# Mask products ahead of the query-key products in the score banks

**Profiler page.** How to read it: one execution, slowest core, us unless ns; L and a number is a source line. 1 busy time by engine, 2 the same in 40 slices (tenths; PEclk the granted TensorE clock), 3 DMA queues, 4 the chain that set the end, 5 groups by cost and what they waited for, 6 DMA issues and landing times.

```text
span 942.4 us, 15361 instructions
## 1 busy us (share of the span) xinstructions
PE 719.6 (76%) x5279; PEld 537.3 (57%) x5287; DVE 595.5 (63%) x1787; ACT 534.4 (57%) x1047; POOL 407.8 (43%) x493
## 2 busy tenths in 40 slices
PE   4688888776699898989823898548878878878733
PEld 3466666544377686676723888515646546546522
DVE  4657776523268888777742443434787788786964
ACT  3677777544546565556412555423486687686653
POOL 4355665421212654444457777487743431120110
PEclk9999999879589988788855999856999799889965
DMA  9200000002200100011112444511101000000000
GB/s 303 65 12 23 23 12 12 12 12 62 51 1 13 35 25 25 23 35 35 36 37 57 107 112 104 152 49 44 32 12 29 23 13 12 1 12 13 1 11 23
DMA packets 37276, 39.08 MB, mean 41 GB/s; under 512 B 5392, under 2 KB 30032, under 8 KB 36944
## 3 DMA queue, kind: packets, MB, share of 16 engines
q1 hardware_dynamic: 30800, 24.70, 9.3%
q0 software_dynamic: 6400, 13.40, 5.4%
HBM read 22.71 MB, written 15.37 MB: 40 GB/s over the span
## 4 chain that ended last, share of the span: by engine, by line
PE 43%; DVE 20%; ACT 17%; POOL 9%; issue 7%; DMA 4%; another core or an unknown queue 0%; DVEq 0%; SPq 0%; ACTq 0%; POOLq 0%
PE banks L1392 36%; PE banks L1388 4%; PE banks L1438 3%; POOL arena L583 3%; DVE mx L945 3%; ACT arena L655 2%; ACT arena L643 2%; POOL arena L612 2%; ACT arena L687 2%; ACT arena L667 2%; ACT arena L678 2%; DMA arena<-xs_scratch,row_i 2%; DVE arena L958 1%; DVE am L1276 1%; DVE arena L947 1%
## 5 line engine op out<-in xcount | busy, mean ns | idle before, releaser
L1392 PE MATMUL banks<-arena 128*128 128x128 f32 (+2 forms) x2592 | 294.0, 352 | 21.7 <-DVE arena L958 12.0
L1392 PEld LDWEIGHTS banks<-arena 128*128 128x128 f32 (+1 forms) x2592 | 234.4, 180 | 78.6 <-issue 37.3
L1388 PE MATMUL banks<-ident,arena 128*128 128x128 f32 x320 | 57.6, 309 | 63.1 <-ACT arena L643 33.6
L667 ACT ACTIVATE arena<-banks 128x512 f32<-128x512 f32 x128 | 67.7, 597 | 60.6 <-PE banks L1438 60.5
L1388 PEld LDWEIGHTS banks<-ident,arena 128*128 128x128 f32 x320 | 41.1, 158 | 86.9 <-issue 52.4
L945 DVE TENSOR_REDUCE mx<-banks 128x16 f32<-128x1024 f32 x64 | 78.0, 1218 | 19.8 <-PE banks L1392 19.2
L1392 PE MATMUL banks<-arena,w_t 128*128 128x512 f32 x160 | 87.4, 650 | 3.2 <-ACT arena L678 1.5
L1438 PE MATMUL banks<-ident,arena 128*128 128x128 f32 x512 | 73.7, 297 | 15.3 <-DVE arena L947 15.0
L1392 PE MATMUL banks<-w_t,arena 128*128 128x128 f32 x448 | 66.6, 304 | 17.5 <-ACT arena L678 9.5
L947 DVE TENSOR_TENSOR arena<-banks,mx 128x1024 f32<-128x1024 f32 x64 | 78.3, 1224 | 2.2
L583 POOL DMA_INDIRECT arena<-xs_scratch,row_i x72 | 68.0, 944 | 23.8 <-issue 19.5
(11 more groups left out here) (245 smaller groups left out, 1316.3 us busy)
## 6 DMA issues: line engine op xcount, KB each, us to landing
y_scratch<-arena SPq DMA_DIRECT2D x36, 128.0 KB
ctx_now<-in_ctx SPq DMA_DIRECT2D x8, 256.0 KB, 3.2
x_scratch<-arena SPq DMA_DIRECT2D x8, 256.0 KB, 2.4
x_scratch<-arena SPq DMA_DIRECT2D x16, 128.0 KB, 2.3
out<-arena SPq DMA_DIRECT2D x8, 256.0 KB, 2.3
x_all<-x_scratch SPq DMA_DIRECT2D x2, 896.0 KB, 8.9
arena<-xs_scratch,row_i POOLq DMA_INDIRECT x72
row_vec<-in_rows SPq DMA_DIRECT2D x1, 1024.0 KB, 8.3
```

The source lines that it names most:

```text
L667: act.activation(pr_T[:, k % 2, g, :, :, :], banks[:, 2 * (k % 2) + g, :].rearrange("p (r u k) -> p r u k", r=2, u=2), ACT.Exp).then_inc(H ...
L1388: last = pe.transpose(bank_tiles(bank)[:, t, :], tiles[:, t, :], ident[:, :])
L1392: return pe.matmul(dst, lhsT, rhs, start=start, stop=stop, skip_group_check=True)
```

**Starting point.**

| what | us |
|---|---|
| median of three runs | 946.9 |
| the profiled execution's own time | 944.13 |
| span in its profile | 942.4 |
| busy in the span: TensorE matmul | 719.6 (76%) |
| VectorE | 595.5 (63%) |
| ScalarE | 534.4 (57%) |
| GpSimd | 407.8 (43%) |
| chain of waits that ended last: TensorE / VectorE / ScalarE | 43% / 20% / 17% |
| TensorE's mean granted clock, as a share of full speed | 0.865 |

**Task.**

```python
# first layer's second part: 64 positions, batch of 64
scores = jnp.einsum('sbnd,tbnd->bnst', q, k) / np.sqrt(HEAD_DIM)
scores = jnp.where(causal[None, None], scores, -jnp.inf)
probs = jax.nn.softmax(scores, axis=-1)
attn = jnp.einsum('bnst,tbnd->sbnd', probs, v).reshape(s, b, h)
...
# second layer's first part
logits = jnp.einsum('bhqd,bhkd->bhqk', qh, kh) * inv_sqrt_dk
logits = logits + mask * -1000000000.0
attn = jax.nn.softmax(logits, axis=-1)
out = jnp.einsum('bhqk,bhkd->bhqd', attn, vh)
...
return out @ wo + bo
```

**Change tried.** In the masked case (the last loop) the mask's products now open the two banks and the products of queries and keys follow and close them. The waits for queries and masked keys stand behind the mask's products in both cases; the causal case keeps its order of products. The wait for the banks stays ahead of all.

```diff
         def pe_scores(pe, H, f, k, masked):
 
             half, c = k // 2, k % 2
+            if k >= 2:
+                pe.wait_ge(H["ex"], (f * UNITS + k - 1) * 2)
+            bank = [banks[:, 2 * c + g, :] for g in range(2)]
+            if masked:
+                for g in range(2):
+                    mm(pe, bank[g], fold[:, :, :].rearrange("p a q -> p (a q)"), mask_pair[:, :].unsqueeze(1).to_broadcast([P, 8, SEQ]), stop=False)
+                mask_by_halves(pe, bank, mask_bf[:, 2, :], start=False, stop=False)
+            else:
+                mask_by_halves(pe, bank, causal[:, :], stop=False)
             if k == 0:
                 pe.wait_ge(H["q_out"], f + 1)
                 pe.wait_ge(H["km"], (f + 1) * HPG)
-            if k >= 2:
-                pe.wait_ge(H["ex"], (f * UNITS + k - 1) * 2)
-            bank = [banks[:, 2 * c + g, :] for g in range(2)]
-            if not masked:
-                mask_by_halves(pe, bank, causal[:, :], stop=False)
             for pair in range(2):
                 for b in range(2):
                     tok = slice((4 * half + 2 * pair + b) * SEQ, (4 * half + 2 * pair + b + 1) * SEQ)
                     for g in range(2):
                         rows = slice(32 * (2 * c + g), 32 * (2 * c + g) + 32)
                         last = mm(pe, bank[g][SEQ * b:SEQ * b + SEQ, pair * 256:pair * 256 + 256], q_T[rows, tok], km_T[rows, :, tok],
-                                  start=masked and pair == 0, stop=not masked and pair == 1)
-            if masked:
-                for g in range(2):
-                    mm(pe, bank[g], fold[:, :, :].rearrange("p a q -> p (a q)"), mask_pair[:, :].unsqueeze(1).to_broadcast([P, 8, SEQ]), start=False, stop=False)
-                last = mask_by_halves(pe, bank, mask_bf[:, 2, :], start=False)
+                                  start=False, stop=pair == 1)
             last.then_inc(H["s"], 1)
```

**Predicted.** The prediction took no single engine to bound the last loop, and VectorE's softmax as the middle loop's next limit. It summed 0.8 + 1.3 = 2.1 us off 946.9, giving 944.8 us, range 936 to 951 us.

**Effect.** New time over old: 0.9918, so faster.

The changed kernel takes 935.59 us (median of 20 executions), the kernel before 944.06 us (median of 20). The ratio is 0.9918 with a 95% interval of 0.9900 to 0.9936: by this ratio it is 7.7 us faster, with an interval of 6.0 to 9.4 us (the two medians lie 8.5 us apart). That is a small gain, clear of the noise, and several times the 2.1 us of the forecast.

The account below looks back on a forecast made before the run.

Parts of the forecast that it names:

- the clock's slower level: Last loop, strongest way to a longer time: two more units of each of 8 passes slower, 14 us, making 961 us.
- changes of shape: Either end of a last-loop score unit: shape changes between neighbouring products may win or lose a little; counted as nothing.
- The middle loop: Causal products' wait for masked keys: 2.6 us of half products move into it over 8 passes; half, 1.3 us, reaches the end.
- The first unit of the last loop: TensorE's idle 0.78 us in the last loop's first unit can be filled with mask work, counted as 0.8 us won.

**Why the prediction was off by its size.**

The forecast was 2.1 us off, no change that counts; 7.7 us were measured (6.0 to 9.4). The forecast of 944.8 us stood in a range of 936 to 951 us, around a base of 946.9 us that rested on three executions. Over 20 the base turned out lower, 944.06 us, and the measured 935.59 us lies just under the range.

**The main cause.** About half of the gain is a higher granted clock of TensorE in the last loop (the granted clock is the share of full speed that it was given). The mean over whole executions rose from 0.8726 to 0.8799. Among the executions of the kernel before alone, a clock higher by 0.01 goes with 4.5 us less, among those of the changed kernel with 5.1 us less; 0.0073 is thus worth 3.3 to 3.7 us, an estimate from these two slopes. That the clock sets the time was shown by filling TensorE's waits in the last loop with products that do nothing: the old order then took 931.27 us at a clock of 0.8918, against 942.97 us. That the last loop's order moves the clock was shown by leaving the middle loop as it was: the clock was 0.8786, at 938.66 us. With the middle loop's change alone it was 0.8716, at 942.37 us.

**The step that failed: the clock was priced only as a danger.** The prediction named the clock's slower level as the strongest way to a longer time, two more slow units in each pass (from unit 1 of one group to unit 1 of the next) for 14 us, and left it out of the sum. The sign was wrong: the clock rose. The price was too small as well: the prediction's two units make 1.8 us a pass, but where the clock falls between units 1 and 3 of a group, a pass of 32.9 to 33.1 us becomes one of 36 to 38 us. The trace of before already showed four of five passes at 36 us or more and one at 33.10, so there were some 3 us a pass to be had wherever such a fall stayed out or came elsewhere.

**Counting nothing for changes of shape was wrong by 1.6 us.** With the mask first, products of full height follow products of full height: the feed-forward's up products ahead of unit 0, and the transposes ahead of unit 3. Their weights load while those still run, which saves 0.1 us at each of the two places. A pass at the full clock went from 33.10 to 32.90 us, and 8 x 0.20 = 1.6 us (an estimate from that pass). A third 0.1 us, at unit 1, is lost again in a wait for VectorE's subtraction (0.55 us before, 0.66 us after).

**The middle loop: the mechanism was right, the size uncertain.** The prediction let 2.6 us move into the wait for masked keys and half of it reach the end. In a pass at the full clock 0.25 us were gained (25.58 to 25.33 us), 2.0 us over 8 passes if all gain as much. But with this part alone the kernel took 942.37 us, ratio 1.0001 (0.9969 to 1.0032): by time alone no gain is shown. Compared at equal clock, by a straight line through the executions of that comparison, it is 1.2 us faster (an estimate, standard error 0.6).

**The first unit of the last loop: 0.8 us that weren't there.** The wait was filled and then given back: the transposes behind it waited 3.51 us for VectorE, and came 11.74 us after the loop's first row transposes, against 11.78 us before. VectorE had work ahead of this unit that waits over 10 us for a sum from GpSimd, and the trace of before showed that too (10.66 us).

The sum of what was found, 3.3 to 3.7 for the clock, 1.6 for the shapes and 2.0 for the middle loop, is 6.9 to 7.3 us beside 7.7 measured. At equal clock, by one straight line of time against clock for both kernels, the changed kernel is 4.0 us faster (an estimate, standard error 0.5), near the 3.6 of the last two terms. With the idle time filled in both orders, at a clock of 0.8918 and 0.8928, the two differ by 3.9 us. The split remains an estimate, as the mean clock doesn't say where in a pass a fall lands, and that sets its price too: with the new order in units 2 and 3 alone the ratio of 0.9935 is a gain of 6.1 us, at a clock higher by 0.0038, which the slopes price at under 2 us.

**What stays open** is why the new order keeps the clock up. Units 2 and 3, which stand at the place of the costly falls, seem to carry the larger part: 938.35 us with them alone, 940.08 us with units 0 and 1 alone, but the intervals of these two overlap. The shorter pass seems not to be the reason: with one product more in unit 0, which gives the 0.2 us back, the clock was 0.8812 and the time 936.01 us, though a sixth execution that is left out of this took 950.12 us at 0.860. But the old order with a pair of mask products left out of unit 0 also reached 0.8773 and 935.86 us, so a shift in time alone may do as much as the order. The idle times ahead of the falls (1.2 and 0.8 us, or 1.7 us) stand in passes without a fall as well, and what decides between the two was not found. The parts don't add up neatly either: by their ratios the middle loop alone and the last loop alone make 3.8 us together, half of 7.7, which their intervals still allow.

**What to carry to other kernels.**

Where a loop's passes differ in length while two of three engines work the same time in each, read the granted clock pass by pass before costing an edit, and price a change of it both ways; a reordering of equal work can change how often the clock falls and where. A fall costs what the stretch behind it weighs on the chain: here 1.2 us at one place and 3 us or more at another. The Trainium skill, "TensorE: Matmul & The Clock Gate", section on loop structure, says "Whether your matmuls stay warm is determined by your loop nest"; here that agrees with the mean granted clock of 0.8726 for one order of the same products and 0.8799 for the other.

Mask or bias products that need no late data may open the banks, and here they did best behind products of the same height (0.1 us at a place). But a wait so filled pays only if the engine behind it isn't waiting for something else: of 0.78 us in the last loop's first unit nothing was left.

**What had not been expected of the hardware.**

- Added products made the kernel faster: 12 useless mask products a pass took 11.7 us off the old order, with the mean granted clock up from 0.8726 to 0.8918.
- Passes settle into a repeating form, each with its fall at the down products of the feed-forward: with the last loop alone changed four passes in a row took 34.10 to 34.11 us, with units 2 and 3 alone four took 34.21 to 34.22 us, and in the old order with a shorter unit 0 three took 34.14 to 34.15 us.
- A full-height weight load starts under a running full-height product (755.17 us), while a load of 32 rows behind the same kind of product had 0.42 us of idle time in front (794.96 us).
